# First attention: split keys and queries sent through DRAM so that one product carries high and low

## What was changed

The split keys are left in their natural layout (128 channels, high and low), stored to DRAM, and read back per pair of heads into a tile of 128 partitions that holds high, low, high, low of 32 channels; ScalarE (even pairs) and GpSimd (odd pairs) copy that tile once more to round it. The queries go through DRAM in the same way into one tile per pair. One product for each half of the keys then gives the scores. A third key piece is projected before the first batch, the key pieces move to other steps, and the low part of the first context is shared between GpSimd and VectorE. In the diff, cut to its core, `key_rows` of ScalarE is like that of GpSimd.

```diff
-KEYS_AT, VALUES_AT, NEXT_KEYS_AT = (0, 2), (1, 3, 5, 7), (4, 6)
+KEYS_AT, VALUES_AT = 0, (1, 2, 5, 6)
+NEXT_KEYS_AT, NEXT_KEYS = (3, 4, 7), ((0, 0), (0, 1), (1, 0))
+KEY_SLOTS, KEY_PAIRS, COPIES, LAID_OUT = 4, D // PAIR_W, 4, 3
 ...
 # SP
+            def store_keys(piece, n, c, half):
+                sp.wait_ge(piece_taken, piece)
+                sp.dma_start(k_parts[c][:, :, half * 512:(half + 1) * 512].rearrange("h p n -> p h n"), k_split[(2 * c + half) % 2][:].bitcast(F32))\
+                    .then_inc(k_stored, 16)
+                sp.wait_ge(k_stored, 16 * n)
+            def load_keys(b, c):
+                for r in range(PAIRS):
+                    i = PAIRS * c + r
+                    if b or c:
+                        sp.wait_ge(*copied(b if c else b - 1, (i + PAIRS) % 8))
+                    for z in range(2):
+                        sp.dma_start(k_rows[i % KEY_SLOTS][64 * z:64 * (z + 1)], k_parts[c][:, PAIR_W * r:PAIR_W * (r + 1), :])\
+                            .then_inc(k_landed[i % KEY_SLOTS], 16)
+            for c in range(DC):
+                sp.wait_ge(q_lo_ready, c + 1)
+                sp.dma_start(q_parts[:, c * P:(c + 1) * P, :].rearrange("h p n -> p h n"), q_split[:, :, c, :].bitcast(F32)).then_inc(q_stored, 16)
+            sp.wait_ge(q_stored, 16 * DC)
+            load_queries(0)
+            for half in range(2):
+                store_keys(half + 1, half + 1, 0, half)
+            load_keys(0, 0)
 ...
+            def batch(b):
+                store_keys(piece_at(b, KEYS_AT), 4 * b + 4, 1, 1)
+                load_keys(b, 1)
+                sp.wait_ge(heads_ready, STACKS * b + STACKS)
+                load_queries(b + 1)
+                for half in range(2):
+                    store_keys(piece_at(b, NEXT_KEYS_AT[half]), 4 * b + (5 + half), 0, half)
+                load_keys(b + 1, 0)
 ...
 # POOL
+            def key_rows(b, i):
+                pool.wait_ge(k_landed[i % KEY_SLOTS], 64 * b + (64 if i >= KEY_SLOTS else 32))
+                if b or i >= KEY_SLOTS:
+                    pool.wait_ge(scores_done, 8 * b + (i - 3))
+                nc.gpsimd.tensor_copy(k_pair[i % KEY_SLOTS][:], k_rows[i % KEY_SLOTS][:]).then_inc(odd_ready, 1)
 ...
             for b in range(1, B - 1):
                 diagonals(b - 1, 1)
+                key_rows(b, 3)
+                context_low(b + 1, (b + 1) % 2)
+                key_rows(b, 5)
                 next(taps_parts)
-                context_low(b + 1, (b + 1) % 2)
                 diagonals(b, 0)
+                key_rows(b, 7)
+                key_rows(b + 1, 1)
                 split_heads(b + 1)
             diagonals(B - 2, 1)
+            for i in (3, 5, 7):
+                key_rows(B - 1, i)
             next(taps_parts)
             for _ in taps_parts:
                 pass
 ...
 # ACT, key_piece (DVE's loses its loop over g in the same way)
-                for g in range(2):
-                    at = slice(64 * g, 64 * g + 64)
-                    nc.scalar.activation(k_stack[at, DC * c + g, half * 512:(half + 1) * 512], pb(bank)[at, :], ACT.Identity,
-                                         bias=part(first, FIRST, "bk")[at, c:c + 1]).then_inc(k_hi_ready, 1)
+                nc.scalar.activation(k_split[(2 * c + half) % 2][:, 0, :], pb(bank), ACT.Identity,
+                                     bias=part(first, FIRST, "bk")[:, c:c + 1]).then_inc(k_hi_ready, 1)
 ...
 # PE
                     for half in range(2):
-                        for n, q in enumerate(q_stack):
-                            done = mm(pb(2 * (i % 2) + half), q[:, g, 2 * (i % 2):2 * (i % 2) + 2, :],
-                                      k_stack[:, g, half * 512:(half + 1) * 512], n == 0, n == 1)
+                        done = mm(pb(2 * (i % 2) + half), q_pair[:, i], k_pair[i % KEY_SLOTS][:, half * 512:(half + 1) * 512], True, True)
```

More of the change, by code:

```diff
@@ L194, in build @@
         place["stage"] = base + STAGE_AT
-        ctx_hi, ctx_lo = [], []
+        ctx_hi, ctx_lo, ctx_raw = [], [], []
         for k in range(2):
             ctx_hi.append(sb("stage", f"ctx_hi{k}", [P, DC, KEYS], F32R))
+            ctx_raw.append(nc.alloc_sbuf_tensor_at(f"ctx_raw{k}", [P, DC, KEYS], F32, offset=place["stage"]))
             ctx_lo.append(sb("stage", f"ctx_lo{k}", [P, DC, KEYS], F32R))
         top = place["phase"]
-        ctx_raw = sb("phase", "ctx_raw", [P, DC, KEYS])
+        s4g = [sb("phase", f"s4_g{k}", [P, MODES, DC * NSTATE]) for k in range(6)]
+        s4p = sb("phase", "s4_p", [P, 8, MODES * DC, NSTATE])
+        s4 = {n: sb("phase", "s4_" + n, [P, DC * NSTATE]) for n in ("wr", "wi", "ew")}
+        s4v = sb("phase", "s4_v", [P, 7, DC * NSTATE])
+        s4t = sb("phase", "s4_t", [P, DC * NSTATE])
+        s4s = sb("phase", "s4_s", [P, 14, MODES, DC])
+        s4dt = sb("phase", "s4_dt", [P, DC])
+        s4l = [sb("phase", f"s4_l{k}", [P, B, DC, MODES]) for k in range(2)]
         w_kv = [[sb("phase", f"w_{n}_{part_of}", [P, DC, D], F32R) for part_of in ("hi", "lo")] for n in "kv"]
-        k_stack = sb("phase", "k_stack", [P, STACKS, KEYS], F32R)
+        k_split = [sb("phase", f"k_split{k}", [P, 2, KEYS // 2], F32R) for k in range(2)]
+        k_rows = [sb("phase", f"k_rows{k}", [P, KEYS]) for k in range(KEY_SLOTS)]
+        k_pair = [sb("phase", f"k_pair{k}", [P, KEYS], F32R) for k in range(KEY_SLOTS)]
         V = sb("phase", "V", [P, KC, D])
+        q_split = nc.alloc_sbuf_tensor_at("q_split", [P, 2, DC, TOK], F32R, offset=place["phase"])
         probs = [sb("phase", f"probs{k}", [P, KEYS]) for k in range(2)]
         probsT = [sb("phase", f"probsT{k}", [P, KC, PAIRS, P]) for k in range(DC)]
-        q_part = [sb("phase", f"q_{n}", [P, STACKS, TOK], F32R) for n in ("hi", "lo")]
-        q_stack = [sb("phase", f"q_stack_{n}", [P, STACKS, 4, S], F32R) for n in ("hi", "lo")]
+        heads_of = sb("phase", "heads_of", [P, 2])
+        wq_c = sb("phase", "wq_c", [P, DC, D])
+        bq_c = sb("phase", "bq_c", [P, DC])
+        q_rows = sb("phase", "q_rows", [P, KEY_PAIRS, S])
+        q_pair = sb("phase", "q_pair", [P, KEY_PAIRS, 2, S], F32R)
         negmax_raw = [sb("phase", f"negmax_raw{k}", [P, 1]) for k in range(2)]
@@ L214, in build @@
         attn = sb("phase", "attn", [P, DC, P])
[L216 to L223, removed]
         place["phase"] = top
@@ L299, in build @@
         place["common"] = common_end
+        q_parts = nc.dram_tensor("q_parts", (2, D, TOK), F32, kind="Internal").ap()
+        k_parts = nc.dram_tensor("k_parts", (DC, 2, P, KEYS), F32, kind="Internal").ap()
         bc_rows = nc.dram_tensor("bc_rows", (2, NSTATE, TOK), F32, kind="Internal").ap()
@@ L428, in build @@
         share_before = DC * B
-        last_taken, last_before = q_done, STACKS
+        last_taken, last_before = q_done, DC
         up_done, gelu_done, down_done = sem("up_done"), sem("gelu_done"), sem("down_done")
@@ L452, in build @@
         c_landed = raw_loaded[2:2 + SPLIT_ROWS]
+        k_landed, k_stored, q_stored, q_landed = rows_landed[:KEY_SLOTS], *rows_landed[KEY_SLOTS:KEY_SLOTS + 3]
+        rows_before = (64 * B,) * KEY_SLOTS + (64 * B, 16 * DC, 64 * B, 0)
         first_tap, exp_soft, projected = (sem(n) for n in ("first_tap", "exp_soft", "projected"))
@@ L460, in build, with copied @@
             sem(n) for n in ("hid_hi_ready", "hid_lo_ready", "down1_done", "combined1"))
+        even_ready, odd_ready, copies_before = gate1_exp, logits1_done, COPIES * B
+        def copied(b, i):
+            return (odd_ready if i % 2 else even_ready), COPIES * b + (i // 2 + 1)
         def a_held(h, m):
@@ L496, in piece_at @@
         def piece_at(b, step, last=False):
-            return 8 * b + (3 + step - sum(last and step > at for at in NEXT_KEYS_AT))
+            return 8 * b + (4 + step - sum(last and step > at for at in NEXT_KEYS_AT))
         wf_loaded = [(s, 16) for s in loaded.values()] + [(ctx_loaded, 16 * B), (mask_loaded, 16 * TC), (raw_loaded[0], raw_loads(0))]
@@ L516, in _, with load_queries @@
             sp.dma_start(b2[:], d["b2"]).then_inc(loaded["b2"], 16)
-            with sp.Fori(0, B - 1) as n:
-                sp.wait_ge(ctx_lo_ready, DC * n + DC)
-                sp.dma_start(ctx_raw[:], d["ctxT"][bass.ds(n + 1, 1)].rearrange("a p c n -> p (a c) n")).then_inc(ctx_loaded, 16)
+            def load_queries(b):
+                for z in range(4):
+                    sp.dma_start(q_rows[PAIR_W * z:PAIR_W * (z + 1)],
+                                 q_parts[z // 2, :, b * S:(b + 1) * S].rearrange("(r q) s -> q r s", q=PAIR_W)).then_inc(q_landed, 16)
@@ new lines, in _ @@
+            for c in range(DC):
[6 more added lines that the diff above has]
+            load_keys(0, 0)
+            sp.wait_ge(ctx_loaded, 16)
+            sp.dma_start(ctx_raw[1][:], d["ctxT"][1]).then_inc(ctx_loaded, 16)
@@ new lines, in _, with next_context @@
+            store_keys(3, 3, 1, 0)
+            def batch(b):
[6 more added lines that the diff above has]
```

(129 more changed lines are left out.)

19 lines of the change are left out of this document (8 added, 11 removed).

## The program it belongs to

```python
q = split_heads(query @ w_q.T + b_q)
k = split_heads(key @ w_k.T + b_k)      # key = value = ctx, 8 x 1024 x 256
v = split_heads(value @ w_v.T + b_v)
scores = jnp.einsum('bhqd,bhkd->bhqk', q, k) / scale
attn = jax.nn.softmax(scores, axis=-1)
ctx = jnp.einsum('bhqk,bhkd->bhqd', attn, v)
out = ctx.transpose(0, 2, 1, 3).reshape(B, -1, D_MODEL) @ w_o.T + b_o
...
x = x + attention(layernorm(x))
x = x + s4_convolution(layernorm(x))    # its filter is also computed from parameters
x = x + mixture_of_16_experts(layernorm(x))
x = x + masked_attention_mamba_and_second_mixture(...)
```

## The kernel as it stood

| | before |
|---|---|
| measured, median of 3 | 811.33 us |
| profiled execution, own time | 808.4 us |
| its span | 806.6 us |
| PE busy | 716.6 us (89%) |
| DVE busy | 584.9 us (73%) |
| ACT busy | 418.8 us (52%) |
| POOL busy | 433.0 us (54%) |
| PE busy from 80 to 110 us | 29.57 of 30 us |
| DMA from 80 to 110 us | 36 GB/s, share 0.11 |

### Its profile

How to read it: one execution, slowest core, us unless ns; L and a number is a source line. 1 busy time by engine, 2 the same in 40 slices (tenths; PEclk the granted TensorE clock), 3 DMA queues, 4 the chain that set the end, 5 groups by cost and what they waited for, 6 DMA issues and landing times.

```text
span 806.6 us, 14667 instructions
## 1 busy us (share of the span) xinstructions
PE 716.6 (89%) x5248; PEld 560.1 (69%) x5248; DVE 584.9 (73%) x1209; ACT 418.8 (52%) x777; POOL 433.0 (54%) x418
## 2 busy tenths in 40 slices
PE   5899999999999997999999999997986775776886
PEld 2677777777777776999999999983553222322676
DVE  4788778787787957427777777526473999998586
ACT  3765656565665543366666666532347544432331
POOL 5637344263552711777777878374123879864130
PEclk9999999999999997999999999999999889989999
DMA  7111010110101139999989998987334600001000
GB/s 313 56 47 54 1 54 9 43 52 0 52 0 52 53 129 410 362 353 383 399 327 340 335 343 338 371 324 298 153 137 144 276 0 0 1 0 39 1 0 27
DMA packets 21225, 126.60 MB, mean 157 GB/s; under 512 B 2304, under 2 KB 6800, under 8 KB 13872
## 3 DMA queue, kind: packets, MB, share of 16 engines
q1 hardware_dynamic: 18288, 118.00, 38.5%
q0 software_dynamic: 2880, 7.87, 2.5%
HBM read 115.04 MB, written 10.81 MB: 156 GB/s over the span
## 4 chain that ended last, share of the span: by engine, by line
PE 57%; DVE 17%; POOL 10%; issue 7%; ACT 5%; DMA 2%; DVEq 0%; SPq 0%; ACTq 0%; POOLq 0%; PEldq 0%
PE banks L1853 51%; DVE banks L1759 6%; PE banks L1918 4%; DVE k_stack L1326 3%; POOL inject L924 3%; POOL y_rows L878 2%; ACT k_stack L982 1%; DVE negmax_raw L1378 1%; ACT ctx_hi L974 1%; DMA first<-in_first 1%; POOL f_lo L944 1%; DMA y_slots<-y_tile 1%; POOL rstd L622 1%; DVE shown L1769 1%; PE banks L2086 1%
## 5 line engine op out<-in xcount | busy, mean ns | idle before, releaser
L1853 PE MATMUL banks<-xT,raw 128*128 128x128 f32 x992 | 150.6, 275 | 0.6 <-DVE xT L1581 0.6
L1853 PEld LDWEIGHTS banks<-xT,raw 128*128 128x128 f32 x992 | 134.5, 191 | 3.4 <-issue 1.2
L858 POOL TENSOR_TENSOR w_lo<-raw,w_hi 128x1024 fp32r<-128x1024 f32 x48 | 113.3, 2385 | 2.0 <-ACT w_hi L1067 1.0
L1853 PE MATMUL banks<-shown,table 128*128 128x512 f32 x128 | 72.3, 696 | 42.4 <-DVE shown L1769 35.7
L995 ACT ACTIVATE probs<-banks,negmax 128x1024 f32<-128x1024 f32 x64 | 71.5, 1117 | 58.5 <-DVE negmax L1381 57.8
L924 POOL TENSOR_TENSOR inject<-BCbc,drive 128x1024 f32<-128x1024 f32 x32 | 75.0, 2352 | 36.5 <-DVE banks L1759 20.9
L1098 ACT ACTIVATE banks<-banks,later 128x128 f32<-128x128 f32 x192 | 65.2, 340 | 53.4 <-PE banks L1853 52.0
L1378 DVE TENSOR_REDUCE negmax_raw<-banks 128x1 f32<-128x1024 f32 x64 | 78.0, 1218 | 20.6 <-PE banks L1853 20.5
L1853 PEld LDWEIGHTS banks<-shown,table 128*128 128x128 f32 x128 | 24.6, 212 | 86.7 <-DVE shown L1769 67.8
L1587 DVE CAST mid_hi<-banks 128x128 fp32r<-128x128 f32 x192 | 55.4, 289 | 33.1 <-ACT banks L1098 31.3
L1759 DVE TENSOR_TENSOR_SCAN banks<-banks,inject 128x1024 f32<-128x1024 f32 x32 | 73.2, 2288 | 3.4 <-POOL inject L924 3.3
(11 more groups left out here) (312 smaller groups left out, 1752.1 us busy)
## 6 DMA issues: line engine op xcount, KB each, us to landing
raw<-in_w SPq DMA_DIRECT2D x31, 2048.0 KB, 9.1
ctx_raw<-in_ctxT SPq DMA_DIRECT2D x8, 1024.0 KB, 4.7
ctxT<-in_ctxT SPq DMA_DIRECT2D x4, 2048.0 KB, 8.8
ctxN<-in_ctxN SPq DMA_DIRECT2D x4, 2048.0 KB, 11.2
BCbc<-bc_rows SPq DMA_DIRECT2D x6, 1024.0 KB, 14.3
x_slots<-zero SPq DMA_DIRECT2D x1, 3968.0 KB, 12.2
y_slots<-y_tile POOLq DMA_DIRECT2D x28, 128.0 KB, 6.9
wf<-in_w SPq DMA_DIRECT2D x9, 384.0 KB, 4.8
```

Source lines behind the costliest of these rows:

```text
L858: nc.gpsimd.tensor_tensor(w2_lo[i % WB][:, cols], raw[i % WB][:, EW // 2:][:, cols], w2_hi[i % 2][:, cols].bitcast(F32), ALU.subtract).the ...
L1853: return nc.tensor.matmul(o, lhsT, rhs, start=start, stop=stop)
```

## On the chip

Run time went up by 68.4%.

The kernel became much slower: 1363.54 us, the median of 10 runs (1358.71 to 1368.04), against 810.86 us before (10 runs, 803.97 to 812.5); the ratio is 1.684 (95% interval 1.679 to 1.688).

The account below looks back on a forecast made before the run. TensorE was taken to set the pace inside the attention. Terms 29.4 + 4 - 3.7 - 8 - 4 - 11 left about 7 us gain, so 811.3 would become 804 us, range 793 to 816.

Parts of the forecast that it names:

- strongest way to a loss: Copies and filter parts on GpSimd, or the keys' DRAM round trip, cost TensorE 2 us every batch: 820 us; slower 0.27.
- the saving: Attention, score products on TensorE: two of four dropped in each of 64 steps, 29.4 us in all, 3.7 per batch.
- as long as the new transfers keep ahead: Attention: condition under which all 29.4 us of dropped score products lie on the path.
- The 4 us that key pieces with half the instructions were to give back: Key pieces on ScalarE and VectorE: half the instructions may cut TensorE's short waits for them by some 4 us.
- The middle batches: GpSimd's filter parts now stand behind the context's low part and ahead of the diagonals: 4 us lost for all batches.
- The start: Before the first scores: queries, then keys, are stored and loaded through DRAM; partly overlapped, 8 us lost.
- The last batch: GpSimd's pair copies precede the filter; TensorE waits about 11 us longer for diagonals in step 5, losing 3.7 us saving.

## Afterwards

### Why the prediction was wrong

The forecast was a gain of 7 us (804 us, with 820 as the strongest way to a loss). The kernel takes 1363.5 us.

**The step that failed: the saving lies on the path "as long as the new transfers keep ahead".** They did not keep ahead. The sum held no term for the loads of the keys in the middle batches; the only transfer it priced, for the start, was one of 512 KB to 128 partitions, 3.6 us. The loads of the keys are of another kind. Each reads high and low of 32 channels as one access pattern whose first dimension has size 2, and while nothing else ran the trace shows a DMA share of 0.13, as much as two of the 16 engines, and 53 GB/s. A batch loads 4.2 MB, 79 us at that rate, where a whole batch took 34.0 us before; it now takes 99.0 us. The stores of keys and the contexts in the same queue came behind those loads; a context took 21.9 us to land in place of 4.7. This is the main cause of the 553 us, and runs show it: with the same bytes, order and waits, but loads of 32 rows without that dimension ("wide loads" below, against the "narrow loads" of the change), the kernel took 858.9 us, 505 us less. With only half of the bytes loaded so, it took 1109.1 us and 66.7 us a batch. With the keys laid out in DRAM so that the same 64 partitions are one run of 64 rows, 859.9 us. So neither the number of partitions or of transfers nor the round trip as such is the cause of the bulk. The pattern could be read in the diff.

**The saving was sized rightly, and realised only in part.** Half of the score products went: the two of a pair take 0.70 us together in the trace after, where the four before started 0.23 us apart. But in the kernel as changed TensorE was busy for 256.7 of the 594.1 us of six batches, and work saved on an engine that waits is worth nothing. Even with wide loads a batch took 35.8 us, where 34.0 less 3.7 should have been about 30. TensorE's busy time fell by 1.9 us a batch there (33.0 to 31.1), and its idle time rose from 1.1 to 4.6 us. Its granted clock was 0.94 on average in these batches, against 1.00 before, and products that the change left alone took longer: the first of a key piece 437 ns on average in place of 391. The 4 us that key pieces with half the instructions were to give back did come: up to the end of batch 6 TensorE waited 4.2 us for VectorE's part of the keys before, and 0.2 us with wide loads.

**The middle batches lost time beside the narrow loads too.** The forecast counted 4 us for all of them, for the parts of the next block's filter that GpSimd now runs ahead of the diagonal matrices of the inverse sums. With wide loads TensorE's wait for those matrices was 2.9 us in six batches, near the forecast, but two waits came that the sum did not hold: 16.0 us for the low part of the next context, 2.7 us a batch, and 6.9 us for the masked queries. GpSimd starts on that low part when ScalarE's high part is there and takes 4.7 us, as it did before the change, when TensorE waited 0.2 us for it in all six; but the key piece that needs it has moved from step 4 to step 3. No run moved it back. When in addition the loads no longer waited for a store to land, the wait for the masked queries fell to 0.8 us, the batch took 33.4 us and the kernel 836.1 us. The same five batches with that wait took 34.9 and 35.9 us in two runs, so it costs some 1.5 to 2.5 us a batch. The way to a loss that the forecast named, some 2 us in every batch for the round trip, was real, but small beside the 65 us of the narrow loads. In the 33.4 us that are left TensorE is busy for 30.2 and idle for 3.2, nearly all of it in the wait for the context.

**The start was right up to the first scores.** 8 us were counted; with wide loads the first scores came at 34.64 against 25.21 us, 9.4 us later, and with the narrow loads at 43.74 us. But with wide loads the rest of batch 0 lost another 9.0 us, 6.6 of them in one wait for the low part of the next context, which the forecast did not count.

**The last batch was right in kind, its wait too small.** GpSimd's copy of pair 7 stands ahead of the filter's rest and the filter ahead of the diagonal matrices, so TensorE was to wait about 11 us longer for them. With wide loads it waited 17.16 us, against 0.73 before, 16.4 us longer; in the kernel as changed, where that copy waits 20.8 us for its load, 34.20 us. With the matrices put ahead of the filter the wait was 4.87 us and the kernel, with wide loads, 842.0 us.

The sum with these sizes, for the profiled execution with wide loads, whose span is 44.6 us longer than before: TensorE's products with those diagonal matrices, two in each batch, put 18.4 us of it up to the end of batch 0 (80.34 against 61.96 us), 10.4 us in the next six batches (294.88 against 266.12, less those 18.4), and 13.9 us up to the first of them in the last batch (324.20 against 281.54, less 28.8); the last 1.9 us come later. The forecast for the same stretches was a gain.

### What to carry to other kernels

Price a transfer by its access pattern and not by its bytes alone: look for a small first dimension, such as the 2 here, and split it off into transfers of its own (858.9 us here) or merge it with the next in the layout (859.9 us). A low DMA share with engines waiting for transfers was the sign of it: 0.13 is as much as two of 16. When a tuned loop gets new work on a helper engine, follow that engine's order through the last round too, where it can hold back the one small result that the main engine needs.

### What was not expected of the hardware

- The issuing queue itself was held up: to issue eight narrow loads took 24.79 us, and the four small transfers of queries behind them 10.17 us. Sixteen of the loads of 32 rows were issued in 7.29 us, about 0.46 us each.
- With loads of 32 rows the DMA engines moved 231 GB/s at a share of 1.01 while such loads ran, yet up to 405 GB/s later in the same run, in a slice of its page in which expert weights are loaded. What limits the loads was not tried.
- TensorE's granted clock was lower where it worked less: 0.69 on average from 100 to 700 us after the change against 1.00 in the attention before. From 331 to 350 us, when it did nothing, it stood at 0.50, the lower of its two levels (1.2 of 2.4 GHz). A pair's two score products took 1.19 us at 43.74 us, after 20.60 us without work, and 0.70 us at 302.78, after 4.13. Beside the 65 us that a batch takes longer this is a consequence and no cause.
